# Table copy, weight loads and routing steps reordered in the shared stage of a mixture-of-experts kernel

## The edit

The block table's copy (rows_of_tables) runs at tile 3 ahead of the z product, and not at tile 4. The SyncE queue issues expert 1's load right after the table, the store of w_token and expert 2's load next, and the third expert's load behind them, ahead of the wait for the first gather. Counting, slot and weighing steps on VectorE go behind the z product; decode goes from tile 6 into the middle of expert 1's split at tile 5. ScalarE's numbering is cut in two, with one part ahead of the gate of tile 5. The tiles pick and picked lie in raw place 0 and no longer in place 1.

```diff
--- before.py
+++ after.py
@@ -137,8 +137,8 @@
 
         c_ahead = at("c_ahead", [P, TILES, CE, CE], raw_at + place_bytes, BF16)
         c_net = at("c_net", [P, TILES, CE, CE], raw_at + 2 * place_bytes, BF16)
-        pick = at("pick", [P, TILES, TOPK, E], raw_at + place_bytes + 4 * TILES * CE * CE)
-        picked = at("picked", [P, TILES, TOPK, E], raw_at + place_bytes + 4 * TILES * (CE * CE + TOPK * E))
+        pick = at("pick", [P, TILES, TOPK, E], raw_at)
+        picked = at("picked", [P, TILES, TOPK, E], raw_at + 4 * TILES * TOPK * E)
         lang_i = sb("lang_i", [P, TILES], I32)
         acond = sb("acond", [P, DC, ER + CE])
         bcond = sb("bcond", [P, D])
@@ -338,12 +338,6 @@
             for t in range(TILES):
                 sp.wait_ge(y_ready, t + 1)
                 sp.dma_start(y_dram[t * P:(t + 1) * P, 0:D], y_sb[:, t]).then_inc(y_stored, 16)
-            sp.wait_ge(w_ready, 1)
-            sp.dma_start(y_dram[0:TOK, D:YROW].rearrange("(t p) e -> p t e", p=P), w_token[:]).then_inc(w_stored, 16)
-
-
-            sp.wait_ge(tables_ready, 1)
-            entries = sp.value_load(entry_count[0:1, 0:1], min_val=TOPK + 1, max_val=ENTRIES)
 
             def load(n, place):
                 row = sp.value_load(table[0:1, ROW, bass.ds(n, 1)], min_val=1, max_val=E)
@@ -356,15 +350,20 @@
                 sp.wait_ge(w_loaded[place], 2 * 16 * (turn + 1))
                 sp.sem_inc(raw_ready, 1)
 
-            for n in range(1, RAWS):
-                load(n, n)
+            sp.wait_ge(tables_ready, 1)
+            load(1, 1)
+            sp.wait_ge(w_ready, 1)
+            sp.dma_start(y_dram[0:TOK, D:YROW].rearrange("(t p) e -> p t e", p=P), w_token[:]).then_inc(w_stored, 16)
+            load(2, 2)
+            sp.wait_ge(w_split, 1)
+            load(RAWS, 0)
+            entries = sp.value_load(entry_count[0:1, 0:1], min_val=TOPK + 1, max_val=ENTRIES)
             for n in range(1, RAWS):
                 announce(n, 0)
 
             sp.wait_ge(gathered[0], 16)
-            for n in range(RAWS, TOPK + 1):
-                sp.wait_ge(w_split, n - (RAWS - 1))
-                load(n, n % RAWS)
+            sp.wait_ge(w_split, 2)
+            load(RAWS + 1, 1)
             for n in range(RAWS, TOPK + 1):
                 announce(n % RAWS, n // RAWS)
 
@@ -468,13 +467,15 @@
                     act.wait_ge(rows_landed[buf], turn * 16)
                 nc.scalar.copy(o_sb[:, buf], psO[par][:]).then_inc(o_ready, 1)
 
-            def number(half):
+            def number_tiles(half):
 
                 act.wait_ge(block_ready, half + 1)
                 for t in range(TILES // 2):
                     mine = block_token[half][:, t * TOPK:(t + 1) * TOPK]
                     last = nc.scalar.activation(mine[:, :, 1], mine[:, :, 0], ACT.Copy, scale=float(P * (half * TILES // 2 + t)))
                 last.then_inc(tiles_numbered, 1)
+
+            def number_tokens(half):
                 mine = block_token[half][:, :, 0]
                 act.wait_ge(tiles_numbered, half + 1)
                 nc.scalar.activation(mine, mine, ACT.Copy, scale=const("token")[:, 0:1]).then_inc(token_ready, 1)
@@ -507,9 +508,14 @@
                     high_z(t - 1, (t - 1) % 2)
                 if t == TILES - 1:
                     high_x(0, 0)
+                if t == 5:
+                    number_tokens(0)
                 gate(t, t % 2)
+                if t == 4:
+                    number_tiles(0)
                 if t == TILES - 3:
-                    number(1)
+                    number_tiles(1)
+                    number_tokens(1)
                     fixed(1, 0, THIRD, None)
                 if t == TILES - 2:
                     fixed(1, THIRD, PIECES, None)
@@ -519,9 +525,6 @@
                     fixed(2, 2 * THIRD - PIECES, PIECES, None)
                 if t >= 1:
                     evacuate(t - 1, (t - 1) % 2, (t - 1) % OUTS, (t - 1) // OUTS)
-                if t == 4:
-                    number(0)
-
             def split_at(b):
                 return table[0:1, SPLIT, bass.ds(b, 1)]
 
@@ -816,11 +819,11 @@
                         low_w(entry, to, of, k)
 
 
-            after_z = {1: [order_choices], 2: [count_entries], 3: [count_groups, part_slots],
-                       4: [rows_of_tables, lambda: blocks_of_slots(0), lambda: blocks_of_slots(1)],
-                       5: [lambda: lanes(0, CHOICES // 4, CHOICES // 2), lambda: lanes(1, 0, CHOICES // 4)], 6: [decode]}
+            after_z = {1: [order_choices], 3: [count_groups, rows_of_tables],
+                       4: [lambda: blocks_of_slots(0), lambda: blocks_of_slots(1)],
+                       5: [lambda: lanes(0, CHOICES // 4, CHOICES // 2), lambda: lanes(1, 0, CHOICES // 4)]}
             after_product = {0: [lambda: rank_experts(TILES // 2 - 1), choose], 1: [assign_blocks],
-                             2: [tabulate, assign_slots], 3: [weigh],
+                             2: [count_entries, tabulate], 3: [assign_slots, part_slots, weigh],
                              4: [lambda: lanes(0, 0, CHOICES // 4)],
                              5: [lambda: lanes(1, CHOICES // 4, CHOICES // 2)]}
             for t in range(TILES):
@@ -834,7 +837,9 @@
                 for routing in after_product.get(t, []):
                     routing()
                 if t == TILES - 3:
-                    fixed(1, 0, THIRD)
+                    fixed(1, 0, HALF)
+                    decode()
+                    fixed(1, HALF, THIRD)
                 if t == TILES - 2:
                     fixed(1, THIRD, PIECES)
                     fixed(2, 0, 2 * THIRD - PIECES)
```

## The computation

```python
# x: (8, 128, 512) = 1024 tokens of 512; y is the conditioned layer's output (base + low-rank part)
scores = sigmoid(y @ gate_w.T) + bias                # 16 experts
topk_w, topk_idx = top_k(scores, 4)
topk_w = topk_w / (sum(topk_w, axis=-1) + 1e-20)
cw = sum(one_hot(topk_idx, 16) * topk_w[..., None], axis=1)
z = silu(einsum('th,eih->eti', y, Wg)) * einsum('th,eih->eti', y, Wu)      # inner width 256
out = einsum('eti,ehi->th', z * cw.T[:, :, None], Wd)
out = out + silu(y @ Sg.T) * (y @ Su.T) @ Sd.T       # the shared expert, for all tokens
return x + out
```

## Baseline

| what | value |
|---|---|
| time, median of 3 | 300.02 us (300.0 to 300.16) |
| profiled execution, its own time | 299.38 us |
| its span in the profile | 297.6 us, mean granted clock 0.991 |
| PE busy | 277.1 us (93%) |
| DVE / ACT / POOL busy | 159.3 / 145.3 / 109.9 us |
| chain that ended last | PE 68%, DMA 11%, DVE 10%, ACT 3%, issue 3% |

### One profiled run, no edit

How to read it: one execution, slowest core, us unless ns; L and a number is a source line. 1 busy time by engine, 2 the same in 40 slices (tenths; PEclk the granted TensorE clock), 3 DMA queues, 4 the chain that set the end, 5 groups by cost and what they waited for, 6 DMA issues and landing times.

```text
span 297.6 us, 6043 instructions
## 1 busy us (share of the span) xinstructions
PE 277.1 (93%) x1422; PEld 221.3 (74%) x1423; DVE 159.3 (54%) x322; ACT 145.3 (49%) x298; POOL 109.9 (37%) x94
## 2 busy tenths in 40 slices
PE   6989999998989989999999999989999999999950
PEld 3977888776767758787888888868888888787730
DVE  1893653888787586825534733873655523232310
ACT  3716623322666476735635644864656434343320
POOL 0000000002207147553754554464565566445430
PEclk9999999999999999999999999999999999999996
DMA  7995112005795999999997696597474765656252
GB/s 241 408 348 211 70 37 103 5 2 70 147 355 150 348 288 302 281 259 254 280 300 156 110 315 124 109 280 136 101 132 87 142 99 110 115 110 111 37 70 35
DMA packets 17494, 50.88 MB, mean 171 GB/s; under 512 B 3536, under 2 KB 3536, under 8 KB 17424
## 3 DMA queue, kind: packets, MB, share of 16 engines
q0 software_dynamic: 9744, 22.61, 40.4%
q1 hardware_dynamic: 7136, 25.81, 24.1%
q10 hardware_dynamic: 576, 2.10, 1.8%
HBM read 35.75 MB, written 16.85 MB: 177 GB/s over the span
## 4 chain that ended last, share of the span: by engine, by line
PE 68%; DMA 11%; DVE 10%; ACT 3%; issue 3%; SPq 2%; POOLq 1%; ACTq 0%; DVEq 0%
PE bank L924 20%; PE bank L926 19%; PE bank L925 19%; DMA raw<-weights 6%; PE bank L1012 5%; DMA wcond<-cond_w 3%; PE bank L989 2%; DVE w_lo L639 2%; ACT w_hi L432 1%; PE bank L950 1%; DMA xg<-y_rows,row_i 1%; DVE z_lo L790 1%; SPq L352 1%; POOLq L93 1%; SPq L346 1%
## 5 line engine op out<-in xcount | busy, mean ns | idle before, releaser
L1197 POOL DMA_INDIRECT out_rows<-o_sb,row_i x34 | 54.4, 1600 | 38.3 <-issue 16.0
L924 PE MATMUL bank<-w_hi,x_hi 128*128 (+1 forms) x152 | 63.2, 416 | 0.3 <-issue 0.3
L926 PE MATMUL bank<-w_hi,x_lo 128*128 (+1 forms) x152 | 59.5, 392 | 0.0
L925 PE MATMUL bank<-w_lo,x_hi 128*128 (+1 forms) x152 | 59.4, 391 | 0.0
L1180 POOL DMA_INDIRECT xg<-y_rows,row_i x39 | 41.2, 1055 | 47.7 <-DVE acond L805 34.9
L639 DVE TENSOR_TENSOR w_lo<-raw,w_hi (+1 forms) x72 | 45.6, 687 | 14.4 <-ACT w_hi L432 13.8
L432 ACT CAST w_hi<-raw (+1 forms) x72 | 39.9, 621 | 12.1 <-SPq L357 8.2
L469 ACT COPY o_sb<-bank 128x512 f32<-128x512 f32 x46 | 26.8, 583 | 35.2 <-PE bank L926 35.2
L924 PE MATMUL bank<-w_hi,z_hi 128*128 (+1 forms) x92 | 37.7, 410 | 6.3 <-DVE z_lo L790 6.3
L790 DVE TENSOR_TENSOR z_lo<-bank,z_hi 128x256 fp32r<-128x256 f32 x46 | 19.4, 421 | 41.4 <-ACT z_hi L459 40.0
L455 ACT ACTIVATE bcond<-bank 128x256 f32<-128x256 f32 x46 | 17.7, 385 | 48.7 <-PE bank L926 48.5
(11 more groups left out here) (158 smaller groups left out, 378.7 us busy)
## 6 DMA issues: line engine op xcount, KB each, us to landing
raw<-weights SPq DMA_DIRECT2D x24, 768.0 KB, 7.3
y_rows<-y_sb SPq DMA_DIRECT2D x8, 256.0 KB, 2.0
out_rows<-o_sb POOLq DMA_DIRECT2D x8, 256.0 KB, 6.9
xT<-x_t ACTq DMA_DIRECT2D x3, 512.0 KB, 7.6
xg<-y_rows,row_i POOLq DMA_INDIRECT x39, 3.9
out_rows<-o_sb,row_i POOLq DMA_INDIRECT x34, 5.0
xT<-x_t SPq DMA_DIRECT2D x1, 512.0 KB, 7.1
wcond<-cond_w SPq DMA_DIRECT2D x1, 512.0 KB, 9.2
```

The source lines that it names most:

```text
L924: mm(acc, hi(c), wh(c), start=(c == 0), stop=False)
L925: mm(acc, hi(c), wl(c), start=False, stop=False)
L926: last = mm(acc, lo(c), wh(c), start=False, stop=(c == of - 1))
L1197: pool.indirect_dma_start(out=out, out_offset=bass.IndirectOffsetOnAxis(ap=row_i[:, b:b + 1], axis=0), in_=o_sb[:, b % OUTS], in_offset=No ...
```

## Expected

TensorE was taken to bound the kernel, with only its holes to win: 2.0 us between low z of tile 6 and block 5 plus 1.3 us in the shared stage, 300.0 - 3.3 = 296.7 us, range 294.8 to 299.3.

## Measured

Run time went down by 1.4%.

| | before | changed |
|---|---|---|
| time, median of 4 runs each | 300.09 us (300.0 to 300.67) | 295.66 us (295.37 to 297.15) |
| ratio to before, 95% interval | | 0.9858 [0.982, 0.9897] |
| profiled execution, time / span | 299.38 / 297.6 us | 295.37 / 293.6 us |
| PE busy | 277.1 us (93%) | 275.6 us (94%) |
| chain that ended last: PE / DMA | 68% / 11% | 75% / 3% |

The kernel is 4.4 us faster, 1.1 us more than forecast. TensorE has the same number of matmuls, and the granted clock is 0.991 in both profiles.

A forecast was written before the change was run, and what follows sets the result against it.

The forecast's parts named there:

- The table's copy near 72, and the first load 3 us earlier: VectorE's table copy moves from 75.35 to near 72; the first load's transfer, from 78.77, should come 3 us earlier.
- The third load no longer behind the gather: Third load's transfers, 96.13 to 108.8 us, no longer wait for the first gather; TensorE's low z stood behind the waiting split.
- 3.2 us as lost between the low z of tile 6 and that of block 5: From 93.12 to 129.57: seven steps take 36.4 us, an undisturbed step 4.75; 3.2 us lost, 2.0 counted as won.
- 1.3 us as won in the shared stage before 93 us: Shared stage before 93 us: 1.3 us won of roughly 2 us of TensorE's waits lying there.
- 4.5 us in seven places: TensorE's waits for low z between 48 and 126 us, the holes that can be won.
- TensorE must still wait for the tables before down 2, and low z 3 stands behind three routing steps: Shared stage before 93 us: the reasons given for counting only 1.3 of roughly 2 us as won.
- Decode to about 86.5, bound by the inversion, the gather 2 us earlier: Decode on VectorE moves from 88.85 to about 86.5, bound by the inversion; the first gather starts some 2 us earlier.
- What is won by 130 us stays: After 130 us the undisturbed steps are full of matmuls, so the gain is kept: 300.0 - 3.3 = 296.7 us.
- The way to slower, a first gather landing 3 us later for 303 us: w_token's store behind a load, perhaps three loads in flight at the gathers: 303 us if 3 us later; slower, chance 0.08.

## Afterwards

### Why the prediction was right, and where its sum was short

The change made the kernel faster: 300.09 us became 295.66 us, ratio 0.9858 [0.982, 0.9897]. The forecast was 296.7 us, in a range of 294.8 to 299.3. The direction and the main mechanism were right; the sum was 1.1 us short, mostly in the shared stage by its own cut, and one step was worth nothing.

The stretches below run between starts of VectorE's step that writes the low part of z (low z), which TensorE's down product waits for. There is one for each of the shared stage's eight tiles, 0 to 7, and one for each block after it.

The main cause is that the first three experts' loads now leave back to back, and early enough that the third expert's weights are there when its split begins, while TensorE does not wait for the first gather beside them. Each of two parts is needed for the whole gain. With the third load alone put back behind the gather, the second half of it ran from 93.85 to 106.40 us, ScalarE's split waited for it, and the stretch from the shared stage's first low z to block 5's low z took 63.98 us instead of 61.68 (66.37 before): 2.3 us lost. With the table's copy alone put back, that stretch took 64.51 us: 2.8 us lost, of which 1.97 us was TensorE waiting for a gather whose transfer took 7.29 us in place of the changed kernel's 5.2. The two bear on each other: with the third load moved alone in the kernel before, the profile shows 2.7 us won in the block stage and 2.0 us paid at the gather, 0.5 us won in all. The times put that kernel's gain at 1.35 us by the medians (299.64 us against 300.99 us beside it) and at 2.5 us by the ratio (0.9918), so the size of this interplay is not settled. The read of the number of entries and the store of w_token, which moved too, were not put back by themselves.

The rest comes from the shared stage itself. Up to the low z of tile 5 it became 1.74 us shorter, and TensorE's idle time there fell from 2.09 to 0.72 us. Putting ScalarE's numbering back whole cost 1.06 us of that. VectorE's old order of z product and routing cost 0.46 us there and 1.17 us more up to the low z of tile 7, where TensorE waited 1.02 us for the gather, since that order also starts the first load 1.45 us later, counted from low z 0 (10.85 against 9.40).

Point by point:

- The table's copy near 72, and the first load 3 us earlier. The copy ran at 71.53 and the first load was issued at 73.0 instead of 78.22, 5.2 us earlier. The step missed that the queue no longer reads the number of entries, 1.33 us on the chain of before, ahead of the first load. With the copy alone put back, at 75.74, the load was issued 1.47 us after the copy's start, where the kernel before took 2.87 us (75.35 to 78.22).
- The third load no longer behind the gather. Right: ScalarE's waits for loads between 48 and 126 us went from 8.2 us to none, and TensorE had no idle time from 100 to 130 us. Before, the row of those waits was this one (us in total, times, longest); the changed kernel has none.

```profile
ACT w_hi L432 <- SPq L357: 8.2, 4, 2.8
```

- The forecast took 3.2 us as lost between the low z of tile 6 and that of block 5 and counted 2.0 of them as won. On that cut 1.8 us were won (36.45 to 34.63). But low z of tile 6 is a poor mark: it came 2.47 us earlier (90.65), while the down product that waits for it began only 1.26 us earlier on TensorE (92.55 for 93.81). From low z 7, where TensorE waits in both kernels (0.58 and 0.61 us), 3.03 us were won (30.29 to 27.26), and TensorE's own starts, from the down product of tile 6 to that of block 5, say the same (37.65 to 34.62). By that mark this term was 1.0 us too small.
- The forecast counted 1.3 us as won in the shared stage before 93 us. On its own cut, low z 0 to 6, it was 2.87 us (29.92 to 27.05), and this is the term that was mis-sized; up to low z 7 it was 1.66 us. The step named the holes but only what would take some back, and left out the split of ScalarE's numbering, worth 1.06 us.
- Counting only TensorE's waits, 4.5 us in seven places, sets the limit too low, because a hole costs more than its idle time. In the kernel before, the second matmul behind the hole of 1.08 us starts 1.81 us after the last one ahead of it; two starts in an unbroken row take 0.46 us (0.23 us each), so the hole cost 1.35 us.

```profile
104.47 0.39 PE L926 MATMUL bank<-w_hi,x_lo 128*128 x1
105.94 0.50 PE L924 MATMUL bank<-w_hi,z_hi 128*128 128x512 f32 x1 [1.08 <-DVE z_lo L790]
106.28 0.40 PE L925 MATMUL bank<-w_lo,z_hi 128*128 128x512 f32 x1
```

- TensorE must still wait for the tables before down 2, and low z 3 stands behind three routing steps. The second came true: low z 3 ran at 75.87, later than before's 75.01, and TensorE waited 0.64 us for it. The first did not cost idle matmul time: down 2 began at 71.06 instead of 71.77.
- Decode to about 86.5, bound by the inversion, the gather 2 us earlier. The gather was issued 2.95 us earlier (86.93), but the turn of x could start only 1.2 us earlier (92.14 against 93.30), and with decode alone put back the stretch took 61.65 us against 61.68. Nothing was won by it.
- What is won by 130 us stays. Right: from block 5's low z to the end all kernels took 167.9 to 169.0 us.
- The way to slower, a first gather landing 3 us later for 303 us. Its condition did come true where the third load was moved alone: that gather landed at 96.72 us, 3.5 us later than before's 93.26 (2.4 us later counted from each profile's first low z, 63.20 and 64.28). But that kernel was not slower, 299.64 us against 300.99 us beside it, since the block stage gave 2.7 us back. The price of 303 us was wrong because it counted the wait and not what the same load saves later.

The gather's transfer took 3.38 and 3.57 us with two loads ahead of it, and 4.2 to 7.3 us with three; in the changed kernel, putting the third load back behind the gather took it from 5.2 to 3.57 us. The Trainium skill, "DMA: Bandwidth & Descriptors", section "Issuing engines are not separate DMA queues", says that transfers started by the scalar, sync or gpsimd engine run on the same 16 DMA engines and interleave; the traces agree, since a gather issued by GpSimd took up to 7.29 us beside loads issued by SyncE.

### What to carry to other kernels

A prefetch has two neighbours: the consumer it must reach in time and the latency-bound transfer it must not meet. Here, moving a bulk load ahead of a gather paid in full only with the loads started early enough for the gather not to land late; look for what keeps the first load back (a table copied late, a register read ahead of it) before reordering the queue. To size such a gain, measure between two marks at which the bounding engine stands in the same place in its step, best between that engine's own starts. Look also for long bookkeeping that can be cut in two around a short operation that others wait for.

### What the runs showed that was not expected

- The first gather lands when the loads ahead of it let it. Issued 1.0 us later (87.92 in place of 86.93) it landed at the same time, 92.1 us, its transfer being 4.18 us and not 5.2.
- With three loads ahead, the gather landed 19.1 to 19.3 us behind the first load's issue in four kernels (92.14 - 73.00 in the changed one, 92.10 - 73.04 with decode put back, 94.32 - 75.05 with VectorE's order put back, 92.0 - 72.83 with the numbering put back) and 17.4 us in the two whose loads began later (94.64 - 77.21 with the table's copy put back, 96.72 - 79.32 with the third load alone moved). Why the later start is followed by the shorter time was not tried.
- Reading one count from SBUF into the SyncE queue stood in the chain for 1.33 us, three times the 0.27 + 0.15 us that each later row number took. With the count's read moved behind the loads and the table's copy put back, the first read in its place took 0.48 + 0.18 us.
